# Attention block on one core: where the value heads are turned to token rows

## The chip, the cores and the metric

The kernel runs on one core of one Trainium2 chip. The metric is the device time of one execution in microseconds (us); comparisons use the median of several runs. TensorE is called PE in the profile, its weight loads PEld, VectorE DVE, ScalarE ACT, GpSimd POOL, SyncE SP.

## What is computed

A Flamingo-style gated block on 32 sequences of 64 tokens with 512 channels, all in fp32: cross-attention with 32 query heads and 8 key/value heads of 128 channels, then a gated mixture of 64 rank-8 experts. The part that the change touches is the values.

```python
q = (query @ Wq).reshape(nb, q_len, H, D).transpose(0, 2, 1, 3)      # H = 32, D = 128
k = (key @ Wk).reshape(nb, q_len, KVH, D).transpose(0, 2, 1, 3)      # KVH = 8
v = (value @ Wv).reshape(nb, q_len, KVH, D).transpose(0, 2, 1, 3)
q = q * cos + _rotate_half(q) * sin
k = k * cos + _rotate_half(k) * sin
k, v = jnp.repeat(k, GROUPS, axis=1), jnp.repeat(v, GROUPS, axis=1)  # 4 query heads for each k/v head
scores = jnp.einsum('bhqd,bhkd->bhqk', q, k) / jnp.sqrt(jnp.float32(D))
scores = jnp.where(mask == 0, jnp.float32(-1e9), scores)
x = jnp.einsum('bhqk,bhkd->bhqd', jax.nn.softmax(scores, axis=-1), v)
x = x.transpose(0, 2, 1, 3).reshape(nb, q_len, H * D)
return x @ Wo
# block: x = x + tanh(g0) * attn(layernorm(x), ctx);  x = x + tanh(g1) * experts(layernorm(x))
```

## The kernel before

The 2048 tokens are two halves of 1024. In each half an iteration treats one key/value head with its four query heads, so there are 8 iterations in a half and 16 in all (`it` 0 to 15). The first and the eighth iteration of a half are written out (`first`, `closing`), the six between them are a hardware loop on every engine. An iteration has four ticks `s` = 0 to 3: the half's 1024 tokens are two groups of 512 (`g` = `s // 2`, eight sequences each), and in each group the four query heads are two pairs (`pair` = `s % 2`). All work on an engine runs in the order in which the program lists it, and engines meet by semaphores.

Every fp32 matmul of the projections is three products of fp32r high and low parts (`three_products`, lines 1057 to 1059), four chunks of 128 channels each: a unit is 12 matmuls of 128x512 into one of three banks `proj_ps`. Units come in the order `SEQ`: Q0a Q0b K0 V0 Q1a Q1b Q2a Q2b K1 V1 Q3a Q3b, bank = position modulo 3. `ahead(s)` says which are made in tick s: [Q1a, Q1b], [Q2a, Q2b, K1, V1], [Q3a, Q3b], and in tick 3 [Q0a, Q0b, K0, V0] of the next iteration. K and Q units are rotated: ACT copies the bank with its halves swapped to `swapped` (lines 573, 574), POOL multiplies by the sine (437), DVE multiplies the bank by the cosine in place (778) and adds the two (794).

What PE does in a tick of the loop:

- scores of the group for two heads, 32 small matmuls into `soft_ps` (L1248)
- in pair 0 (ticks 0 and 2): one unit, **the turn of the values**, one unit, output projection of tiles 0 and 1 (second half of their sum, 12 matmuls in all), transposes of the probabilities into the same bank `soft_ps` (L1290), output projection of tiles 2 and 3 (24 matmuls)
- in pair 1 (ticks 1 and 3): three units, transposes of the probabilities, the V unit, first half of the sum of output tiles 0 and 1 (12 matmuls)
- probabilities times values into `attn_ps` (L1313), reading `v_tok`

Either kind of tick has 60 matmuls of 512 columns. DVE does the softmax: mask (895), maximum (897), subtraction (899), after ACT's exponential the sum (906), reciprocal (908) and scaling (910). Between them it takes the low parts of the last tick's attention output (814), later the rotations, and it adds finished output tiles from `y_ps` to `resid` (806).

A value unit V0 or V1 comes out of the projection as channels x tokens and is needed as tokens x channels. Before the change ACT copies the bank to a slot of `swapped` (`lift_values`, L580, in the tick in which the unit is made), PE turns it in four 128x128 transposes into `soft_ps` between the first two units of the next tick (`turn_values`, L1136), after DVE's mask has read the scores from that bank, and DVE copies the bank to `v_tok` (`keep_values`, L798) after it has scaled the probabilities. `bank_free` is PE's wait before it writes to a `proj_ps` bank again, `staging_free` ACT's before it writes to a slot of `swapped`.

In the first iteration of a half DVE also takes statistics of later tokens at the end of ticks 1 and 3 (`group_stats`, L729, and `moments`, L737 to L746), in the closing one it normalises them.

Of the kernel before, what the change touches and what calls it, by code (L numbers as in the profile page):

```python
# [24 lines left out]
GROUPS = HT // GROUP  # L25
GT = GROUP // P
GB = GROUP // S
PAIRS = H // KVH // 2
TICKS = PAIRS * GROUPS
EXPERTS, RANK, TOP_K, ROUTER = 64, 8, 16, 16  # L30
# [38 lines left out]
def before(u, back, opening):  # L69

    order = OPENING if opening else SEQ
    return (order[u - back], 0) if u >= back else (SEQ[u - back + PROJ], 1)


def flamingo_block(nc, x, ctx_t, mask, pos, gains, wq, wo, wkv, a_t, b_t, router_t, keys_t, rope, ident, out):
    with ExitStack() as stack:
# [202 lines left out]

        def x_cols(j, t):  # L280
            return slice((j % 2) * GROUP + t * P, (j % 2) * GROUP + (t + 1) * P)


        def boundary(half, first, closing):
# [226 lines left out]
        def _(act):  # L511
# [42 lines left out]
                for table, ps in zip([cos_t, sin_t], trig_ps[half][g]):  # L554
                    nc.scalar.copy(table[:, cols], ps[:, :]).then_inc(trig_ready, 1)

            def staging_free(u, it, opening):

                name, back = before(u, 2, opening)
                _, r, g = place(name, opening and not back)  # L560
                if opening and back:
                    return
                if r is None:
                    act.wait_ge(v_turned, (it - back) * GROUPS + g + 1)
                else:
                    act.wait_ge(rope_done, (it - back) * ROT + r + 1)

            def swap(name, it, opening=False):
                u, r, _ = place(name, opening)
                act.wait_ge(proj_done, it * PROJ + (u + 1))  # L570
                staging_free(u, it, opening)
                ps = proj_ps[u % BANKS]
                nc.scalar.copy(swapped[0:D // 2, u % 2, :], ps[D // 2:D, :])  # L573
                nc.scalar.copy(swapped[D // 2:D, u % 2, :], ps[0:D // 2, :]).then_inc(swap_done, 1)  # L574
# [15 lines left out]
            def iteration(half, it, first=False, closing=False):  # L590
                tick0 = it * TICKS
                h = half + 1 if closing else None
                ending = h == HALVES
                for s in range(TICKS):
                    g, pair = s // PAIRS, s % PAIRS
                    last = ending and s == 3
                    units = ahead(s)
                    owner = it + 1 if s == 3 else it

                    act.wait_ge(shift_done, tick0 + (s + 1))  # L600
                    nc.scalar.activation(soft[:, :, :], soft[:, :, :], ACT.Exp, scale=SM_SCALE).then_inc(exp_done, 1)
                    if last:
                        copy_route(0)
                    else:
                        swap(units[0], owner)
                    if s == 1:
                        wo_part(0, it + 1)
                    if s == 2 and not ending:
                        wq_part(0, it + 2)
                    if s == 2 and ending:  # L610
                        act.wait_ge(proj_done, it * PROJ + SEQ.index("V1") + 1)
                        router_part()
                    if s == 3 and not ending:
                        wq_part(1, it + 2)
                    if first and half == 0 and s == 0:
                        turned_hi(1, 0)
                        turned_hi(1, 1)
                    if not last:
                        swap(units[1], owner)
                    if first and half == 0 and s == 0:  # L620
                        piece_part(0, 2)
                        piece_part(0, 3)
                    tables = None
                    if closing and s == 2 and not ending:
                        tables = 0
                    if first and half == 1 and s == 0:
                        tables = 1
                    if tables is not None:
                        fill_tables(1, tables)
                    if s == 1:  # L630
                        wo_part(1, it + 1)
                    if s == 2 and not ending:
                        wkv_part(it + 2)
                    if closing and s == 0:
                        piece_part(h, 0)
                    if closing and s == 1:
                        piece_part(h, 1)
                    if s == 3 and not last:
                        swap(units[2], owner)
                    if s == 1:  # L640
                        swap(units[2], owner)
                    turning = None
                    if closing and s >= 1:
                        turning = 2 * h + s // 3, 2 if s == 2 else 0
                    if first and s == 0:
                        turning = 2 * half + 1, 2
                    if turning and tables is None:
                        turned_hi(turning[0], turning[1])
                        turned_hi(turning[0], turning[1] + 1)

                    act.wait_ge(probs_turned, tick0 + (s + 1))
                    act.wait_ge(attn_done, tick0 + s)
                    nc.scalar.copy(prob_t[:, :], soft_ps[:, :]).then_inc(probs_copied, 1)
                    if tables is not None:
                        turned_hi(turning[0], turning[1])
                        turned_hi(turning[0], turning[1] + 1)
                    if pair == 1 and not last:
                        lift_values(units[3], owner)
                    if closing and s == 3:
                        piece_part(h, 2)  # L660
                        piece_part(h, 3)
                    if last:
                        gate_exponential(0)

                    act.wait_ge(y_done, (it * GROUPS + g) * GT)
                    for b, done in enumerate([even_done, attn_done]):
                        act.wait_ge(done, tick0 + (s + 1))
                        nc.scalar.copy(o_hi_v[pair][:, b], attn_v[b]).then_inc(o_hi_ready, 1)  # L668
# [50 lines left out]
        def _(dve):  # L719
# [73 lines left out]
                        dve.wait_ge(scores_done, it * TICKS + int(name[1]))  # L793
                nc.vector.tensor_tensor(dst, proj_ps[u % BANKS][:, :], swapped[:, u % 2, :], ALU.add).then_inc(rope_done, 1)  # L794

            def keep_values(it, g):
                dve.wait_ge(v_turned, it * GROUPS + g + 1)
                nc.vector.tensor_copy(v_tok[:, g * GT:(g + 1) * GT, :].rearrange("p t d -> p (t d)"),  # L798
                                      soft_ps[:, :]).then_inc(v_copied, 1)

            def add_output(half, it, g, t):
                m = it * GROUPS + g
# [71 lines left out]
            def iteration(half, it, first=False, closing=False):  # L874
# [4 lines left out]
                for s in range(TICKS):  # L879
# [30 lines left out]
                    nc.vector.tensor_tensor(soft[:, :, :], soft[:, :, :], per_row(row_inv[:, :], S),  # L910
                                            ALU.mult).then_inc(probs_done, 1)
                    if pair == 0:
                        keep_values(it, g)
                    if start and s == 0:
                        normalise(1, 2)
                        normalise(1, 3)
# [17 lines left out]
                    if pair == 1 and not last:  # L934
                        times_cos(units[2], owner)
                        add_rotated(units[2], owner)
                    if outputs:
                        add_output(done_half, done_it, done_g, 2)
                        if tables:
                            token_lo(turning[0], turning[1])  # L940
                            token_lo(turning[0], turning[1] + 1)
                        add_output(done_half, done_it, done_g, 3)
# [111 lines left out]
        def _(pe):  # L1054
# [32 lines left out]
            def bank_free(u, it, opening):  # L1087

                name, back = before(u, BANKS, opening)
                if opening and back:  # L1090
                    return
                _, r, g = place(name, opening and not back)
                if r is None:
                    pe.wait_ge(v_lifted, (it - back) * GROUPS + g + 1)
                else:
                    pe.wait_ge(rope_done, (it - back) * ROT + r + 1)

# [30 lines left out]
                    (wq_hi[:, pair, c, d], wq_lo[:, pair, c, d], x_hi[:, c, cols], x_lo[:, c, cols])  # L1128
                    for c in range(EC)]).then_inc(proj_done, 1)

            def turn_values(it, g):
                u, _, _ = place(f"V{g}")
                pe.wait_ge(v_lifted, it * GROUPS + g + 1)
# [46 lines left out]

            def bottleneck(i):
                if i == 0:
                    pe.wait_ge(v_lifted, NIT * GROUPS)
# [34 lines left out]
            def iteration(half, it, first=False, closing=False):  # L1218
# [13 lines left out]
                for s in range(TICKS):  # L1232
# [25 lines left out]
                        turn_tile(1, 0, None)  # L1258
                        turn_tile(1, 1, None)
                    if pair == 0:  # L1260
                        turn_values(it, g)
                    if last:
                        bottleneck(0)
                    else:
# [155 lines left out]
```

## Time and profile before

| | |
|---|---|
| median of 3 runs | 1230.66 us (1230.2 to 1231.0) |
| the profiled execution | 1230.82 us, span 1229.0 us |
| TensorE clock granted | 0.998 of full |
| PE busy | 1205.4 us, 98% |
| DVE busy | 753.9 us, 61% |
| ACT busy | 483.7 us, 39% |
| POOL busy | 471.3 us, 38% |
| period of a loop iteration | 67.0 us, four ticks |

The span is what the profiler saw between the first and the last instruction; the execution's own time is 1.8 us longer. Times in rows are microseconds from the start of the span unless marked ns. In a timeline each row is one instruction, or a run of equal ones with its count, with the idle time before it and who ended that in square brackets. A row of n equal instructions shows the time from the start of the first to the end of the last.

### The profile page before, as it was taken

What the parts mean: (1) busy time and instruction counts of PE and PEld (TensorE: products, weight loads), DVE (VectorE), ACT (ScalarE), POOL (GpSimd) and SP (SyncE); (2) the same over time, 40 slices, a digit from 0 to 9 for tenths busy, and PEclk for the clock granted to TensorE, in tenths of its full rate; (3) what the DMA queues carried; (4) which work ended last, traced back from release to release, by engine and by line L of the source; (5) the groups of instructions that cost most, each with busy time, mean ns of one, the idle gap of its engine ahead of it and who ended that gap; (6) DMA issues with size and microseconds to landing.
All of it is one profiled execution on the core that took longest, in us unless ns stands there. A gap on an engine that the chain in (4) does not pass through costs nothing.

```text
span 1229.0 us, 21538 instructions
## 1 busy us (share of the span) xinstructions
PE 1205.4 (98%) x7984; PEld 991.3 (81%) x7984; DVE 753.9 (61%) x1329; ACT 483.7 (39%) x767; POOL 471.3 (38%) x278
## 2 busy tenths in 40 slices
PE   5899999999999999999999999999999999999998
PEld 4788888888888888888888888888888888888877
DVE  6867555655555656567665565655565555776654
ACT  4543434343443434355433444343434343431110
POOL 6542435343343424375343434243534334521000
PEclk9999999999999999999999999999999999999999
DMA  7410201011010101122111101010101111100001
GB/s 243 153 53 18 70 17 57 28 34 51 34 51 20 65 0 68 35 83 84 41 52 35 53 17 53 15 68 17 67 19 34 51 34 51 33 29 18 35 35 52
DMA packets 19354, 60.69 MB, mean 49 GB/s; under 512 B 2544, under 2 KB 2672, under 8 KB 19184
## 3 DMA queue, kind: packets, MB, share of 16 engines
q1 hardware_dynamic: 18080, 57.43, 13.5%
q0 software_dynamic: 768, 2.10, 0.6%
q8 instruction: 28, 0.46, 0.1%
q10 hardware_dynamic: 464, 0.60, 0.1%
q14 instruction: 14, 0.11, 0.0%
HBM read 55.92 MB, written 4.19 MB: 49 GB/s over the span
## 4 chain that ended last, share of the span: by engine, by line
PE 97%; DVE 1%; ACT 1%; DMA 1%; POOL 0%; issue 0%; SPq 0%; DVEq 0%; ACTq 0%
PE proj_ps L1057 17%; PE proj_ps L1059 16%; PE proj_ps L1058 16%; PE y_ps L1057 11%; PE y_ps L1059 11%; PE y_ps L1058 11%; PE soft_ps L1248 6%; PE attn_ps L1313 6%; PE soft_ps L1290 2%; PE soft_ps L1136 1%; PE attn_ps L1073 1%; PE soft_ps L1199 1%; DMA resid<-x_dram 1%; PE proj_ps L1177 0%; ACT x_hi L543 0%
## 5 line engine op out<-in xcount | busy, mean ns | idle before, releaser
L437 POOL TENSOR_TENSOR swapped<-swapped,sin_t 128x512 f32<-128x512 f32 x160 | 237.3, 1483 | 601.6 <-ACT swapped L574 599.8
L1057 PE MATMUL proj_ps<-x_hi,wq_hi 128*128 128x512 f32 x512 | 211.3, 413 | 0.0
L1057 PE MATMUL y_ps<-wo_hi,o_hi 128*128 128x512 f32 x512 | 202.8, 396 | 0.0
L1059 PE MATMUL proj_ps<-x_hi,wq_lo 128*128 128x512 f32 x512 | 201.4, 393 | 0.0
L1058 PE MATMUL proj_ps<-x_lo,wq_hi 128*128 128x512 f32 x512 | 200.1, 391 | 0.0
L1059 PE MATMUL y_ps<-wo_hi,o_lo 128*128 128x512 f32 x512 | 199.8, 390 | 0.0
L1058 PE MATMUL y_ps<-wo_lo,o_hi 128*128 128x512 f32 x512 | 199.7, 390 | 0.0
L806 DVE SCALAR_TENSOR_TENSOR resid<-y_ps,gate_gain,resid 128x512 f32<-128x512 f32 x128 | 95.7, 748 | 148.4 <-PE y_ps L1059 148.4
L668 ACT CAST o_hi<-attn_ps 128x512 fp32r<-128x512 f32 x128 | 68.7, 588 | 280.2 <-PE attn_ps L1313 280.2
L895 DVE TENSOR_TENSOR soft<-soft_ps,mask_bias 128x512 f32<-128x512 f32 x64 | 44.3, 692 | 163.5 <-PE soft_ps L1248 163.3
L794 DVE TENSOR_TENSOR q_rot<-proj_ps,swapped 128x512 f32<-128x512 f32 x128 | 87.9, 687 | 86.9 <-POOL swapped L437 74.8
L573 ACT COPY swapped<-proj_ps 64x512 f32<-64x512 f32 x160 | 93.3, 583 | 105.6 <-PE proj_ps L1059 105.5
L1059 PEld LDWEIGHTS proj_ps<-x_hi,wq_lo 128*128 128x128 f32 x512 | 96.2, 188 | 22.1
L1057 PEld LDWEIGHTS proj_ps<-x_hi,wq_hi 128*128 128x128 f32 x512 | 96.4, 188 | 21.4
L778 DVE TENSOR_TENSOR proj_ps<-proj_ps,cos_t 128x512 f32<-128x512 f32 x160 | 110.7, 692 | 2.9 <-ACT swapped L574 0.6
L1059 PEld LDWEIGHTS y_ps<-wo_hi,o_lo 128*128 128x128 f32 x512 | 96.2, 188 | 20.2
L1057 PEld LDWEIGHTS y_ps<-wo_hi,o_hi 128*128 128x128 f32 x512 | 96.3, 188 | 19.1 <-issue 0.4
L1058 PEld LDWEIGHTS y_ps<-wo_lo,o_hi 128*128 128x128 f32 x512 | 96.3, 188 | 18.9
L1058 PEld LDWEIGHTS proj_ps<-x_lo,wq_hi 128*128 128x128 f32 x512 | 96.8, 189 | 17.9
L1057 PE MATMUL proj_ps<-c_hi,wkv_hi 128*128 128x512 f32 x256 | 103.9, 406 | 0.0
L1059 PE MATMUL proj_ps<-c_hi,wkv_lo 128*128 128x512 f32 x256 | 100.6, 393 | 0.0
L1058 PE MATMUL proj_ps<-c_lo,wkv_hi 128*128 128x512 f32 x256 | 100.1, 391 | 0.0
(128 smaller groups left out, 1873.2 us busy)
## 6 DMA issues: line engine op xcount, KB each, us to landing
raw<-wo_dram SPq DMA_DIRECT2D x32, 512.0 KB, 3.5
raw<-wq_dram SPq DMA_DIRECT2D x30, 512.0 KB, 3.2
raw<-wkv_dram SPq DMA_DIRECT2D x15, 512.0 KB, 3.2
raw<-ctx_t_dram SPq DMA_DIRECT2D x8, 512.0 KB, 6.8
out_dram<-q_rot SPq DMA_DIRECT2D x16, 256.0 KB, 2.0
resid<-x_dram SPq DMA_DIRECT2D x4, 512.0 KB, 9.1
resid<-x_dram SPq DMA_DIRECT2D x1, 2048.0 KB, 10.2
raw<-a_t_dram SPq DMA_DIRECT2D x2, 512.0 KB, 3.5
```

The costliest lines, as they stand in the source:

```text
L437: nc.gpsimd.tensor_tensor(swapped[:, u % 2, :], swapped[:, u % 2, :], sin_t[:, g * GROUP:(g + 1) * GROUP], ALU.mult).then_inc(sin_done, 1)
L573: nc.scalar.copy(swapped[0:D // 2, u % 2, :], ps[D // 2:D, :])
L668: nc.scalar.copy(o_hi_v[pair][:, b], attn_v[b]).then_inc(o_hi_ready, 1)
L778: nc.vector.tensor_tensor(proj_ps[u % BANKS][:, :], proj_ps[u % BANKS][:, :], cos_t[:, g * GROUP:(g + 1) * GROUP], ALU.mult).then_inc(cos_ ...
L794: nc.vector.tensor_tensor(dst, proj_ps[u % BANKS][:, :], swapped[:, u % 2, :], ALU.add).then_inc(rope_done, 1)
L806: nc.vector.scalar_tensor_tensor(out=r, in0=y_ps[t % 2][:, :], scalar=gate_gain[:, 0:1], in1=r, op0=ALU.mult, op1=ALU.add).then_inc(y_adde ...
L895: nc.vector.tensor_tensor(soft_v, soft_ps[:, :], bias, ALU.add).then_inc(masked_done, 1)
L1057: nc.tensor.matmul(ps, l_hi, r_hi, start=begin and i == 0, stop=False)
L1058: nc.tensor.matmul(ps, l_hi, r_lo, start=False, stop=False)
L1059: done = nc.tensor.matmul(ps, l_lo, r_hi, start=False, stop=end and i == len(parts) - 1)
L1248: done = nc.tensor.matmul(soft_ps[head * S:(head + 1) * S, b * S:(b + 1) * S], q_rot[:, head, b * S:(b + 1) * S], k_rot[:, g * GROUP + b * ...
L1313: done = nc.tensor.matmul(attn_ps[b][:, t * P:(t + 1) * P], v_tok[rows, g * GT + t, :], prob_t[rows, t * P:(t + 1) * P], start=True, stop= ...
```

## The change

In the iterations 1 to 7 of a half for V0, and 1 to 6 for V1, the value unit takes another way. DVE turns it itself, in 16 instructions `transpose`. Each reads 32 channels (32 partitions) of the bank `proj_ps`, in them 32 tokens of each of the four tiles of 128, and writes these four blocks of 32x32 turned to 32 partitions of `v_tok`; the output's partitions change with every instruction, the input's with every fourth. They run in the tick in which the unit is made, behind the addition of the K unit. ACT's copy, PE's four transposes and DVE's copy fall away for these. V0 and V1 of the first iteration and V1 of the closing one (three in a half, the constant `TURNED`) stay as they were. PE's wait for the bank of a value unit is now on `v_copied`, which DVE signals behind the copy or behind the last of the 16.

```diff
+BLOCK = 32
+TURNED = 3
+        def turned_by_pe(name, half, first, closing):
+            if first:
+                return half * TURNED + int(name[1])
+            return half * TURNED + 2 if closing and name == "V1" else None
...
-            def staging_free(u, it, opening):
+            def staging_free(u, it, opening, turned=None):
...
+                if r is None and turned is None:
+                    name, back = before(u, 4, opening)
+                    r = place(name, opening and not back)[1]
                 if r is None:
-                    act.wait_ge(v_turned, (it - back) * GROUPS + g + 1)
+                    act.wait_ge(v_turned, turned + 1)
                 else:
                     act.wait_ge(rope_done, (it - back) * ROT + r + 1)
...
-                    if pair == 1 and not last:
+                    if s == 1 and (first or closing) or s == 3 and closing and not ending:
                         lift_values(units[3], owner)
...
+            def turn_values(name, it):
+                u, _, g = place(name)
+                dve.wait_ge(proj_done, it * PROJ + (u + 1))
+                dve.wait_ge(attn_done, it * TICKS + (g * PAIRS - 2))
+                by_block = proj_ps[u % BANKS][:, :].rearrange("p (t k j) -> p t k j", t=GT, k=4)
+                for d in range(4):
+                    for k in range(4):
+                        done = nc.vector.transpose(
+                            v_tok[k * BLOCK:(k + 1) * BLOCK, g * GT:(g + 1) * GT, d * BLOCK:(d + 1) * BLOCK],
+                            by_block[d * BLOCK:(d + 1) * BLOCK, :, k, :])
+                done.then_inc(v_copied, 1)
...
                     if pair == 0:
-                        keep_values(it, g)
+                        turned = turned_by_pe(f"V{g}", half, first, closing)
+                        if turned is not None:
+                            keep_values(g, turned)
...
                     if pair == 1 and not last:
                         times_cos(units[2], owner)
                         add_rotated(units[2], owner)
+                        if s == 1 and not (first or closing) or s == 3 and not closing:
+                            turn_values(units[3], owner)
...
-                    pe.wait_ge(v_lifted, (it - back) * GROUPS + g + 1)
+                    pe.wait_ge(v_copied, (it - back) * GROUPS + g + 1)
...
                     if pair == 0:
-                        turn_values(it, g)
+                        turned = turned_by_pe(f"V{g}", half, first, closing)
+                        if turned is not None:
+                            turn_values(it, g, turned)
```

DVE in tick 3 of the first iteration of a half, from the addition of K0 to the next mask, before the change:

```order
L794 TENSOR_TENSOR k_rot<-proj_ps,swapped 128x512 [waits scores_done,sin_done,cos_done]
L729 BN_STATS stats<-resid 128x6 [waits x_rest_landed,var_ready]
L729 BN_STATS stats<-resid 128x6 x3
L737 TENSOR_TENSOR mean<-stats 128x4 [waits normed,stats_ready]
L738 TENSOR_TENSOR gap<-stats 128x4
```

And after it:

```order
L808 TENSOR_TENSOR k_rot<-proj_ps,swapped 128x512 [waits scores_done,sin_done,cos_done]
L823 STREAM_TRANSPOSE v_tok<-proj_ps 32x4x32 [waits attn_done,proj_done]
L823 STREAM_TRANSPOSE v_tok<-proj_ps 32x4x32 x15
L743 BN_STATS stats<-resid 128x6 [waits x_rest_landed,var_ready]
L743 BN_STATS stats<-resid 128x6 x3
L751 TENSOR_TENSOR mean<-stats 128x4 [waits normed,stats_ready]
L752 TENSOR_TENSOR gap<-stats 128x4
```

The 16 transposes stand ahead of the statistics and so ahead of the next iteration's mask. DVE in ticks 1 and 2 of the loop, from the addition of K1 to the first cosine of tick 2, before the change:

```order
L794 TENSOR_TENSOR k_rot<-proj_ps,swapped 128x512 [waits scores_done,sin_done,cos_done]
L894 REGISTER_ALU
L895 TENSOR_TENSOR soft<-soft_ps,mask_bias 128x512 [waits scores_done]
...
L910 TENSOR_TENSOR soft<-soft,row_inv 128x512 [waits inv_done]
L797 REGISTER_ALU
L798 COPY v_tok<-soft_ps 128x512 [waits v_turned]
L777 REGISTER_ALU
L778 TENSOR_TENSOR proj_ps<-proj_ps,cos_t 128x512 [waits swap_done]
```

And after it:

```order
L808 TENSOR_TENSOR k_rot<-proj_ps,swapped 128x512 [waits scores_done,sin_done,cos_done]
L817 ISA
L823 STREAM_TRANSPOSE v_tok<-proj_ps 32x4x32 [waits attn_done,proj_done]
L823 STREAM_TRANSPOSE v_tok<-proj_ps 32x4x32 x15
L921 REGISTER_ALU
L922 TENSOR_TENSOR soft<-soft_ps,mask_bias 128x512 [waits scores_done]
...
L937 TENSOR_TENSOR soft<-soft,row_inv 128x512 [waits inv_done]
L791 REGISTER_ALU
L792 TENSOR_TENSOR proj_ps<-proj_ps,cos_t 128x512 [waits swap_done]
```

The copy behind the scaling (910 before, 937 after) is gone, and the 16 transposes stand ahead of the mask of tick 2.

## Rows read from the trace of the kernel before

**Rows 1.** The page: busy us, share of the span and instructions of each engine.

```profile
PE 1205.4 (98%) x7984; PEld 991.3 (81%) x7984; DVE 753.9 (61%) x1329; ACT 483.7 (39%) x767; POOL 471.3 (38%) x278
```

**Rows 2.** Who waited for whom, PE's own: us in total, times, longest.

```profile
PE attn_ps L1073 <- DVE norm L754: 15.9, 3, 15.2
PE attn_ps L1313 <- ACT prob_t L653: 3.4, 1, 3.4
```

**Rows 3.** Timeline of PE: start us, us; where ticks 1, 2, 3, 0 start.

```profile
316.22 1.15 PE L1248 MATMUL soft_ps<-k_rot,q_rot 128*64 128x64 f32 x32
...
332.73 1.15 PE L1248 MATMUL soft_ps<-k_rot,q_rot 128*64 128x64 f32 x32
...
349.72 1.15 PE L1248 MATMUL soft_ps<-k_rot,q_rot 128*64 128x64 f32 x32
...
366.23 1.15 PE L1248 MATMUL soft_ps<-k_rot,q_rot 128*64 128x64 f32 x32
```

**Rows 4.** Timeline of PE around the values' turn in tick 2.

```profile
336.46 0.39 PE L1059 MATMUL proj_ps<-x_hi,wq_lo 128*128 128x512 f32 x1
336.69 0.60 PE L1136 MATMUL soft_ps<-eye,swapped 128*128 128x128 f32 x4
337.05 0.48 PE L1057 MATMUL proj_ps<-x_hi,wq_hi 128*128 128x512 f32 x1
...
337.60 0.40 PE L1059 MATMUL proj_ps<-x_hi,wq_lo 128*128 128x512 f32 x1
```

**Rows 5.** Timeline of DVE, end of tick 1 and tick 2 of the loop.

```profile
328.53 0.69 DVE L794 TENSOR_TENSOR k_rot<-proj_ps,swapped 128x512 f32<-128x512 f32 x1
333.93 0.69 DVE L895 TENSOR_TENSOR soft<-soft_ps,mask_bias 128x512 f32<-128x512 f32 x1 [4.71 <-PE soft_ps L1248]
...
338.13 0.69 DVE L910 TENSOR_TENSOR soft<-soft,row_inv 128x512 f32<-128x512 f32 x1
338.74 0.68 DVE L798 COPY v_tok<-soft_ps 128x512 f32<-128x512 f32 x1
339.35 0.69 DVE L778 TENSOR_TENSOR proj_ps<-proj_ps,cos_t 128x512 f32<-128x512 f32 x1
```

**Rows 6.** Timeline of ACT: the lift of a value unit, tick 1.

```profile
329.10 0.59 ACT L580 COPY swapped<-proj_ps 128x512 f32<-128x512 f32 x1 [1.43 <-PE proj_ps L1059]
```

**Rows 7.** Timeline of DVE, end of tick 3 of iteration 0, then tick 0.

```profile
93.99 0.69 DVE L794 TENSOR_TENSOR k_rot<-proj_ps,swapped 128x512 f32<-128x512 f32 x1
94.60 2.46 DVE L729 BATCH_NORM_STATS2 stats<-resid 128x6 f32<-128x512 f32 x4
...
97.79 0.16 DVE L746 SCALAR_TENSOR_TENSOR var_eps<-gap,var_eps 128x4 f32<-128x4 f32 x1
99.43 0.69 DVE L895 TENSOR_TENSOR soft<-soft_ps,mask_bias 128x512 f32<-128x512 f32 x1 [1.48 <-PE soft_ps L1248]
...
101.49 1.28 DVE L814 TENSOR_TENSOR o_lo<-attn_ps,o_hi 128x512 fp32r<-128x512 f32 x2
...
103.64 0.69 DVE L910 TENSOR_TENSOR soft<-soft,row_inv 128x512 f32<-128x512 f32 x1
...
106.96 0.75 DVE L806 SCALAR_TENSOR_TENSOR resid<-y_ps,gate_gain,resid 128x512 f32<-128x512 f32 x1 [1.43 <-PE y_ps L1059]
```

**Rows 8.** Timeline of PE in the same tick 0 (first use of o_lo, then two later starts).

```profile
105.40 0.39 PE L1057 MATMUL y_ps<-wo_hi,o_hi 128*128 128x512 f32 x1
...
108.12 0.60 PE L1290 MATMUL soft_ps<-eye,soft 128*128 128x128 f32 x4
108.48 0.48 PE L1057 MATMUL y_ps<-wo_hi,o_hi 128*128 128x512 f32 x1
```

**Rows 9.** Groups of instructions by line: busy us, mean ns, idle before.

```profile
L798 DVE COPY v_tok<-soft_ps 128x512 f32<-128x512 f32 x32 | 21.8, 683 | 0.0
L830 DVE MAX8 top_b<-swapped 128x8 f32<-128x64 f32 x16 | 2.4, 212 | 0.0
```

**Rows 10.** Timeline of POOL in tick 2 of the loop.

```profile
338.21 1.77 POOL L437 TENSOR_TENSOR swapped<-swapped,sin_t 128x512 f32<-128x512 f32 x1 [7.42 <-ACT swapped L574]
```

More of the change, by code:

```diff
@@ L562, in staging_free, with swap @@
                     return
+                if r is None and turned is None:
+                    name, back = before(u, 4, opening)
+                    r = place(name, opening and not back)[1]
                 if r is None:
-                    act.wait_ge(v_turned, (it - back) * GROUPS + g + 1)
+                    act.wait_ge(v_turned, turned + 1)
                 else:
                     act.wait_ge(rope_done, (it - back) * ROT + r + 1)
-            def swap(name, it, opening=False):
+            def swap(name, it, opening=False, turned=None):
                 u, r, _ = place(name, opening)
                 act.wait_ge(proj_done, it * PROJ + (u + 1))
-                staging_free(u, it, opening)
+                staging_free(u, it, opening, turned)
                 ps = proj_ps[u % BANKS]
@@ L618, in iteration @@
                     if not last:
-                        swap(units[1], owner)
+                        swap(units[1], owner, turned=turned_by_pe(f"V{g}", half, first, closing) if pair == 0 else None)
                     if first and half == 0 and s == 0:
@@ L794, in add_rotated, with keep_values @@
                 nc.vector.tensor_tensor(dst, proj_ps[u % BANKS][:, :], swapped[:, u % 2, :], ALU.add).then_inc(rope_done, 1)
-            def keep_values(it, g):
-                dve.wait_ge(v_turned, it * GROUPS + g + 1)
+            def keep_values(g, turned):
+                dve.wait_ge(v_turned, turned + 1)
                 nc.vector.tensor_copy(v_tok[:, g * GT:(g + 1) * GT, :].rearrange("p t d -> p (t d)"),
                                       soft_ps[:, :]).then_inc(v_copied, 1)
+            def turn_values(name, it):
[9 more added lines that the diff above has]
+                done.then_inc(v_copied, 1)
             def add_output(half, it, g, t):
@@ L1129, in project_query, with turn_values @@
                     for c in range(EC)]).then_inc(proj_done, 1)
-            def turn_values(it, g):
+            def turn_values(it, g, turned):
                 u, _, _ = place(f"V{g}")
-                pe.wait_ge(v_lifted, it * GROUPS + g + 1)
+                pe.wait_ge(v_lifted, turned + 1)
                 pe.wait_ge(masked_done, it * TICKS + (g * PAIRS + 1))
@@ L1182, in bottleneck @@
                 if i == 0:
-                    pe.wait_ge(v_lifted, NIT * GROUPS)
+                    pe.wait_ge(v_copied, NIT * GROUPS)
                     pe.wait_ge(rope_done, NIT * ROT)
```

## The prediction, made before the changed kernel ran

> **What bounds the kernel now.** I read the page's first part, then PE's own waits, then the timelines of PE and DVE through one loop iteration. PE is busy for 1205.4 of 1229.0 us, DVE for 61%, ACT and POOL under 40% [rows 1]. PE's waits sum to about 20 us, of which 15.2 are one wait at the start; none in the loop is in the list [rows 2]. So the time is the length of PE's list of instructions, and another engine counts only from the point where it makes PE wait. Rows 3 give PE's list by ticks: tick 1 runs from 316.22 to 332.73, 16.51 us; tick 2 from 332.73 to 349.72, 16.99 us; tick 3 again 16.51 us.
>
> **What PE sheds.** Ticks 1 and 2 have the same scores, the same 60 wide matmuls, the same four transposes of probabilities and the same product with the values; what tick 2 has more is the turn of the values. The difference is 16.99 - 16.51 = 0.48 us [rows 3]. A second reading: the last product ahead of the turn starts at 336.46, the third behind it at 337.60 [rows 4]; at the step of 0.23 us between two wide matmuls (336.46 to 336.69) it would have started at 336.46 + 3 x 0.23 = 337.15, so the turn costs 0.45. The four are not idle filling, since PE waits for nothing there. I take 0.47. V0 is turned by DVE in 7 iterations of a half, V1 in 6: 13 turns, 26 in both halves. 26 x 0.47 = 12.2 us (11.7 to 12.5 by the two readings).
>
> **What ACT and DVE shed** is no gain in itself: ACT loses 26 copies of 0.59 us [rows 6], DVE 26 copies of 0.683 us [rows 9]. The DVE copy stands behind the scaling of the probabilities and ahead of the next cosine (338.13, 338.74, 339.35 in rows 5), so its going brings that cosine forward by 0.61 us, which I use below.
>
> **What DVE takes on.** 16 instructions of 4 x 32 = 128 columns on 32 partitions, out of PSUM. The trace has no such instruction, so I bound its cost c from both sides. Columns: 512 in 683 ns against 64 in 212 ns gives 471 / 448 = 1.05 ns a column [rows 9], so 128 columns take 683 - 384 x 1.05 = 280 ns whole. Lower bound: DVE starts independent 512-column work every 0.61 us [rows 5], less 0.403 for the 384 columns fewer: 0.207 us. Upper bound of the near ones: a block must be read before it can be written turned, 32 columns or 0.034 us more, 0.315 us. Far bound: an instruction that costs what a full copy costs, 0.683 us. I take 0.28. The 0.207 holds between neighbours that use the same partitions; here each writes to others than the one before, for which no row stands, and 0.28 is the whole length of the nearest row, the copy out of PSUM. So a turn takes DVE 16 x 0.28 = 4.5 us (3.3 to 5.0; 10.9 at the far bound), and DVE's busy time goes from 753.9 to about 753.9 + 26 x (4.5 - 0.68) = 853 us.
>
> First the row on neighbours, as above: 0.61 us from start to start for instructions 0.68 to 0.69 us long. The Trainium skill (VectorE: DVE Perf Modes, Two Vector instructions with no wait between them) states that an instruction whose input or output begins in another quadrant of 32 partitions than the last one's waits until all earlier ones have finished. No row of before shows such a pair. By that rule c is the whole length, 0.28, and the sum is the one below; without it c is 0.207 and the outer loss below is nothing, 1.8 us less in the total. The same page (The three transpose paths) gives 311 ns for 128x128 in bf16 on VectorE, and under Rules for kernel authors it sends a 128x128 transpose to TensorE; with an estimate of 0.311 us from it the total would be 1.0 us above mine.
>
> **Where it lies in the loop.** In tick 1 the V unit is ready when ACT lifts it, at 329.10 [rows 6]; DVE begins the addition of K at 328.53 and is free for the next start 0.61 later, at 329.14. The next mask starts at 333.93 after 4.71 us of idleness [rows 5]. The 16 therefore have 4.79 us; at 4.5 us the mask is on time. Were they longer, the mask would be late by 16c - 4.79, and PE still has room in the next tick. I compute that room in tick 0 of iteration 1, whose work is the same [rows 7, 8]. The earliest is o_lo: DVE ends it at 101.49 + 1.28 = 102.77, PE first reads it at 105.40, which becomes 104.93 with the turn gone; less 0.05 for the semaphore (scores end at 332.73 + 1.15 = 333.88, the mask starts at 333.93) the room is **2.1 us**. The others are wider: the probabilities are done at 103.64 + 0.69 = 104.33 and wanted at 108.12 - 0.47 = 107.65; the first output add, 0.75 us long, must start by 108.48 - 0.47 - 0.80 = 107.21 [rows 8], and the cosine ahead of it, moved forward as said, ends at 104.94. So inner ticks cost nothing up to 16c = 4.79 + 2.1, c = 0.43 us.
>
> POOL works next to the 16 in tick 1 and waits 7.42 us before its next sine [rows 10], ACT is idle for the time of its lost copy; neither queue moves a DMA. PE's new wait on `v_copied` for the bank of V1 asks in tick 3 for what DVE did before the mask of tick 2 and is long served.
>
> **The outer place.** In tick 3 of the first iteration of a half the 16 stand ahead of statistics and moments, which now fill 94.60 to 97.79 + 0.16 = 97.95, 3.35 us, with the mask at 99.43 after 1.48 us of idleness [rows 7]. With the turn ahead, the chain ends at 94.60 + 16c + 3.35, and the mask is late by 16c - 1.48: at c = 0.28 by 3.0 us. Over the room of 2.1 PE waits 0.9 us, in each half once: 1.8 us (0 at 0.207, 2 x (5.04 - 1.48 - 2.1) = 2.9 at 0.315). The wait would stand at the first L1057 of the output projection in tick 0 of the second iteration. There are 24 other turns.
>
> **Sum.** 1230.82 (the profiled execution; its span 1229.0 and 1.8 around it) - 12.2 + 1.8 = 1220.4; that execution is 0.16 above the median of 1230.66, so 1220.3 us.
>
> **Rivals.** In general the loss is 2 x (16c - 3.58) + 24 x (16c - 6.89), each only where positive.
>
> 1. *The 16 overlap* (c about 0.207). For it: the step of 0.61 under a length of 0.69 [rows 5]. Against: the change of partitions. The outer loss is gone: 1230.7 - 12.2 = 1218.5. DVE would take 3.3 us a turn.
>
> 2. *Blocks are not pipelined*, each read and then written: another 128 columns, c = 0.28 + 0.134 = 0.414. Inner ticks still hide it (mask late by 1.8, under 2.1); outer 2 x (6.62 - 3.58) = 6.1, so 1224.6. Nothing in the rows shows or excludes it.
>
> 3. *DVE becomes the bound in every turn: slower.* One mechanism: the 16 delay the mask so far that PE waits for o_lo in ticks 0 and 2. It begins at c = 0.43 and eats all the gain at c = 0.444 (2 x 3.52 + 24 x 0.21 = 12.1). At the far bound 0.683 the loss is 2 x 7.35 + 24 x 4.04 = 112, so 1330 us. For it: the instruction uses 32 of 128 lanes and nobody measured it here. Against: it has a quarter of that row's columns.
>
> 4. *The gain does not come to PE*: the 0.47 us are spent waiting for something just behind. Nearest is the output add of tile 0, which ends 0.77 us ahead of its use (106.96 + 0.75 = 107.71 against 108.48), but both move with PE. The time would be 1230.7.
>
> **Chances.** Forecast (c 0.26 to 0.33, 1219.9 to 1221.5) 0.52; rival 1 0.22; rival 2 and what lies between, 0.13; rival 3 0.08; rival 4 0.05. The range reaches over the forecast, rivals 1 and 2, with the gain's own bounds: 1218.5 - 0.3 = 1218.2 to 1224.6, which leaves out 0.13. A measurement of this kernel can tell about 0.2% (2.5 us) from no change; faster by more 0.88, within 0.04, slower by more 0.08 (rival 3).
>
> **What would show it.** Right: ticks 0 and 2 of the loop last 16.5 us like ticks 1 and 3, the period is near 66.1 instead of 67.0; DVE shows 416 transposes of about 0.28 us, start to start alike, and an idle time of a few tenths before the mask of tick 2; PE has two new waits of about 0.9 us, for DVE's L841, near 104 and 605. Wrong: transposes over 0.43 us, PE waits in every even tick, a period above 66.5, or even ticks that stay near 17.0 without a wait.

## The result

| | before | after |
|---|---|---|
| median | 1230.58 us (4 runs, 1230.2 to 1231.0) | 1223.19 us (4 runs, 1222.54 to 1223.92) |
| ratio | | 0.9937, 95% interval 0.9924 to 0.9949 |
| span of the profiled execution | 1229.0 us | 1220.7 us |
| PE busy | 1205.4 us | 1193.2 us |
| DVE busy | 753.9 us | 894.5 us |

The kernel is faster by 7.4 us, 0.6%. The forecast was 1220.3 us in a range of 1218.2 to 1224.6. The two profiled executions differ by 8.3 us in span, and not all of it is the change. In the one of before TensorE's granted clock fell to 0.50 at 48 to 50 us, in iteration 0, and in this one it stayed at 1.00; the tick that starts near 47 us lasts 18.00 us there and 16.49 here, 1.5 us by chance. The other way, this one begins its first tick 0.5 us later. Below I compare the other ticks, which neither touches.

The page of the changed kernel, as in [rows 1], and PE's own waits, as in [rows 2]:

```profile
PE 1193.2 (98%) x7880; PEld 979.3 (80%) x7880; DVE 894.5 (73%) x1719; ACT 468.7 (38%) x741; POOL 465.7 (38%) x278
```

```profile
PE attn_ps L1104 <- DVE norm L768: 15.9, 3, 15.1
PE attn_ps L1346 <- ACT prob_t L667: 3.4, 1, 3.4
PE y_ps L1088 <- DVE o_lo L841: 3.4, 2, 1.7
PE soft_ps L1279 <- DVE q_rot L808: 0.9, 1, 0.9
PE y_ps L1088 <- DVE resid L833: 0.6, 2, 0.3
```

PE is busy for 12.2 us less, and has two kinds of new waits, each twice: those with `y_ps`. The one of 0.9 us for `q_rot` is not new, though [rows 2] leaves it out. It lies ahead of the first tick, and the list of before has it too:

```profile
PE soft_ps L1248 <- DVE q_rot L794: 0.9, 1, 0.9
```

The timeline of PE, starts of ticks 1, 2, 3 and 0 of the loop, answering to [rows 3]:

```profile
314.43 1.15 PE L1279 MATMUL soft_ps<-k_rot,q_rot 128*64 128x64 f32 x32
...
330.94 1.15 PE L1279 MATMUL soft_ps<-k_rot,q_rot 128*64 128x64 f32 x32
...
347.45 1.15 PE L1279 MATMUL soft_ps<-k_rot,q_rot 128*64 128x64 f32 x32
...
363.97 1.15 PE L1279 MATMUL soft_ps<-k_rot,q_rot 128*64 128x64 f32 x32
```

Ticks of 16.51, 16.51 and 16.52 us: tick 2 has lost 16.99 - 16.51 = 0.48. In the list of all tick lengths this holds in 24 places. The other two, tick 0 of the second iteration of each half, are longer than before: 19.02 and 18.99 against 16.99. So 24 x 0.475 = 11.4 us are gained and 2.03 + 2.00 = 4.0 lost, 7.4 in all, which is the difference of the medians. Measured against 16.51, the two ticks hold back 2.51 + 2.48 = 5.0 us.

The same piece of DVE's timeline as [rows 5]:

```profile
326.73 0.69 DVE L808 TENSOR_TENSOR k_rot<-proj_ps,swapped 128x512 f32<-128x512 f32 x1
327.34 5.19 DVE L823 STREAM_TRANSPOSE v_tok<-proj_ps 32x128 f32<-32x128 f32 x16
332.57 0.69 DVE L922 TENSOR_TENSOR soft<-soft_ps,mask_bias 128x512 f32<-128x512 f32 x1
...
336.77 1.72 DVE L937 TENSOR_TENSOR soft<-soft,row_inv 128x512 f32<-128x512 f32 x1
338.41 0.69 DVE L792 TENSOR_TENSOR proj_ps<-proj_ps,cos_t 128x512 f32<-128x512 f32 x1
339.18 0.75 DVE L833 SCALAR_TENSOR_TENSOR resid<-y_ps,gate_gain,resid 128x512 f32<-128x512 f32 x1
```

The 16 take 5.2 us, 0.325 us from one start to the next. Before, the mask came 1.20 us after the tick's start (332.73 to 333.93), now 1.63 (330.94 to 332.57): late by 0.43. And the scaling of the probabilities is 1.72 us long instead of 0.69. It starts 0.12 us behind POOL's multiplication by the sine:

```profile
336.65 1.29 POOL L446 TENSOR_TENSOR swapped<-swapped,sin_t 128x512 f32<-128x512 f32 x1 [7.65 <-ACT swapped L588]
```

Before, the order was the other way: the scaling at 338.13 [rows 5], the sine at 338.21 and 1.77 us long [rows 10]. Over the kernel the scaling takes 1143 ns in the mean against 709, 27.7 us more DVE time:

```profile
L823 DVE STREAM_TRANSPOSE v_tok<-proj_ps 32x128 f32<-32x128 f32 x416 | 129.7, 312 | 5.3
L937 DVE TENSOR_TENSOR soft<-soft,row_inv 128x512 f32<-128x512 f32 x64 | 73.1, 1143 | 2.2
```

The outer place, DVE's timeline, answering to [rows 7]:

```profile
93.63 5.20 DVE L823 STREAM_TRANSPOSE v_tok<-proj_ps 32x128 f32<-32x128 f32 x16
98.85 2.47 DVE L743 BATCH_NORM_STATS2 stats<-resid 128x6 f32<-128x512 f32 x4
...
102.26 0.69 DVE L922 TENSOR_TENSOR soft<-soft_ps,mask_bias 128x512 f32<-128x512 f32 x1
...
104.35 1.29 DVE L841 TENSOR_TENSOR o_lo<-attn_ps,o_hi 128x512 fp32r<-128x512 f32 x2
...
106.50 1.68 DVE L937 TENSOR_TENSOR soft<-soft,row_inv 128x512 f32<-128x512 f32 x1
...
108.70 0.74 DVE L833 SCALAR_TENSOR_TENSOR resid<-y_ps,gate_gain,resid 128x512 f32<-128x512 f32 x1
```

and PE's in the same tick, answering to [rows 8]:

```profile
97.25 1.15 PE L1279 MATMUL soft_ps<-k_rot,q_rot 128*64 128x64 f32 x32
...
103.70 0.39 PE L1090 MATMUL proj_ps<-x_hi,wq_lo 128*128 128x512 f32 x1
105.78 0.47 PE L1088 MATMUL y_ps<-wo_hi,o_hi 128*128 128x512 f32 x1 [1.69 <-DVE o_lo L841]
...
109.49 0.50 PE L1088 MATMUL y_ps<-wo_hi,o_hi 128*128 128x512 f32 x1 [0.28 <-DVE resid L833]
...
116.27 1.15 PE L1279 MATMUL soft_ps<-k_rot,q_rot 128*64 128x64 f32 x32
```

The tick lasts from 97.25 to 116.27. The mask comes 5.01 us after the tick's start (97.25 to 102.26) where it came 1.20 after it (98.23 to 99.43): 3.8 us late. Over the room of 2.1 that is the first wait, 1.7. The second, behind the output add, the forecast did not have.

**Theory A**, after this reading: the gain came to PE in full and the shortfall lies in those two ticks alone. Within it A1 says that two things make PE wait there: the late o_lo, and a scaling that POOL's sine delays by another 1.0 us; A2 that only the first counts. **Theory B**: DVE's load costs PE a little everywhere. The experiments are all edits of the changed kernel. Experiments 2, 4, 6, 7 and 8 leave values unturned or turn them wrongly, and 9 leaves out most of a product with the sine; their output is not the reference's.

### The profile page after: what moved, and what is told of

It reads as the page before. It is cut to its first block, busy times and chain, and to the rows that moved or that the text cites. A ratio compares the mean times of both kernels' runs of the same rounds, so it can differ in the third digit from the quotient of the medians.

```text
span 1220.7 us, 21644 instructions
## 1 busy us (share of the span) xinstructions
PE 1193.2 (98%) x7880; PEld 979.3 (80%) x7880; DVE 894.5 (73%) x1719; ACT 468.7 (38%) x741; POOL 465.7 (38%) x278
## 4 chain that ended last, share of the span: by engine, by line
PE 93%; issue 3%; POOL 2%; DVE 1%; ACT 1%; DMA 1%; SPq 0%; POOLq 0%; DVEq 0%; ACTq 0%
PE proj_ps L1088 16%; PE proj_ps L1090 15%; PE proj_ps L1089 15%; PE y_ps L1088 11%; PE y_ps L1090 10%; PE y_ps L1089 10%; PE attn_ps L1346 6%; PE soft_ps L1279 5%; PE soft_ps L1323 2%; POOL swapped L446 1%; PE attn_ps L1104 1%; PE soft_ps L1230 1%; DMA resid<-x_dram 1%; POOL wq_lo L410 0%; PE proj_ps L1208 0%
## 5 line engine op out<-in xcount | busy, mean ns | idle before, releaser
L446 POOL TENSOR_TENSOR swapped<-swapped,sin_t 128x512 f32<-128x512 f32 x160 | 225.6, 1411 | 588.4 <-ACT swapped L588 586.5
L1088 PE MATMUL proj_ps<-x_hi,wq_hi 128*128 128x512 f32 x512 | 208.0, 406 | 0.0
L833 DVE SCALAR_TENSOR_TENSOR resid<-y_ps,gate_gain,resid 128x512 f32<-128x512 f32 x128 | 95.7, 748 | 106.0 <-PE y_ps L1090 105.2
L823 DVE STREAM_TRANSPOSE v_tok<-proj_ps 32x128 f32<-32x128 f32 x416 | 129.7, 312 | 5.3
L615 ACT ACTIVATE soft<-soft 128x512 f32<-128x512 f32 x64 | 40.5, 632 | 160.3 <-DVE soft L926 160.3
```

What stands on the lines that cost most here:

```text
L446: nc.gpsimd.tensor_tensor(swapped[:, u % 2, :], swapped[:, u % 2, :], sin_t[:, g * GROUP:(g + 1) * GROUP], ALU.mult).then_inc(sin_done, 1)
L823: done = nc.vector.transpose(v_tok[k * BLOCK:(k + 1) * BLOCK, g * GT:(g + 1) * GT, d * BLOCK:(d + 1) * BLOCK], by_block[d * BLOCK:(d + 1) ...
L833: nc.vector.scalar_tensor_tensor(out=r, in0=y_ps[t % 2][:, :], scalar=gate_gain[:, 0:1], in1=r, op0=ALU.mult, op1=ALU.add).then_inc(y_adde ...
L1088: nc.tensor.matmul(ps, l_hi, r_hi, start=begin and i == 0, stop=False)
```

## The experiments

**1. Statistics moved.** The statistics and moments of the second token group go from behind the transposes in tick 3 to tick 2, between the output adds, where DVE has idle times of 1.35, 1.97 and 1.43 us. Nothing is left out.

```diff
+                    early = 2 * (half + 1) + 1 if first and s == 2 else None
+                    if early is not None:
+                        group_stats(early, range(0, 2))
                     if outputs:
                         add_output(done_half, done_it, done_g, 2)
...
+                        if early is not None:
+                            group_stats(early, range(2, GT))
                         add_output(done_half, done_it, done_g, 3)
+                    if early is not None:
+                        moments(early)
...
-                    if first and pair == 1:
+                    if first and s == 1:
                         group_stats(2 * (half + 1) + g)
```

> The changed kernel with one thing moved: in the first iteration of a half the statistics and moments of the second token group stand in tick 2, in the gaps between output adds, and no longer behind the 16 transposes in tick 3. Theory A (the gain of 12.3 us came to PE in full, and 5.0 of it is given back in just two ticks, 19.02 and 18.99 us long instead of 16.51, where transposes and statistics together make the mask 3.8 us late): those two ticks fall to 16.51, no PE wait for DVE's o_lo or resid is left, median 1223.2 - 5.0 = 1218.2 us. Theory B (the shortfall against the forecast lies in DVE's load as such, spread over the loop): the DVE work is the same, so the time stays within 0.5 us of 1223.2.

Measured 1218.30 us (ratio to before 0.9900, 0.9885 to 0.9915). The tick that was 19.02 us is 16.51 now, by PE's timeline, and so is the one that was 18.99 (632.57 to 649.08); PE's waits for o_lo and resid are gone from the list:

```profile
97.44 1.15 PE L1286 MATMUL soft_ps<-k_rot,q_rot 128*64 128x64 f32 x32
...
113.95 1.15 PE L1286 MATMUL soft_ps<-k_rot,q_rot 128*64 128x64 f32 x32
```

and DVE takes the four statistics in its gaps; both output adds behind them still wait for PE (0.16 and 0.78 us), so nothing is late:

```profile
75.79 1.28 DVE L743 BATCH_NORM_STATS2 stats<-resid 128x6 f32<-128x512 f32 x2
77.22 0.75 DVE L833 SCALAR_TENSOR_TENSOR resid<-y_ps,gate_gain,resid 128x512 f32<-128x512 f32 x1 [0.16 <-PE y_ps L1097]
77.89 1.27 DVE L743 BATCH_NORM_STATS2 stats<-resid 128x6 f32<-128x512 f32 x2
79.94 0.75 DVE L833 SCALAR_TENSOR_TENSOR resid<-y_ps,gate_gain,resid 128x512 f32<-128x512 f32 x1 [0.78 <-PE y_ps L1097]
```

Theory A holds and B falls: the same DVE work, 894.0 us busy, costs PE nothing once it is not all in one tick. This version beats both kernels, by 4.9 and 12.2 us.

**2. One transpose of 16**, the floor with DVE's turn as good as free.

```diff
-                for d in range(4):
-                    for k in range(4):
+                for d in range(1):
+                    for k in range(1):
```

> The changed kernel with only the first of the 16 transposes of each turn; the other 15 blocks of the values are not turned, so the output is not the reference's. It gives the time with PE's turn gone and DVE's turn as good as free. Theory A: 1218.2 us, the same as with the statistics moved, all loop ticks 16.51 us. Theory B: clearly below the kernel with the statistics moved, since the load of 26 x 4.9 = 127 us of DVE work is gone.

Measured 1218.17 us (0.9896, 0.9881 to 0.9911), the same as in experiment 1 within the noise. 5 us of DVE work in each of 26 turns cost nothing where they fit.

**3. Both turns.** PE does four transposes again where it shed them, of the unit matrix and without ACT's and DVE's copies.

```diff
                         if turned is not None:
                             turn_values(it, g, turned)
+                        else:
+                            pe.wait_ge(masked_done, it * TICKS + (g * PAIRS + 1))
+                            for t in range(GT):
+                                nc.tensor.transpose(soft_ps[:, t * D:(t + 1) * D], eye[:, :], eye[:, :])
```

> The changed kernel with PE's four transposes kept in all 26 places (of the unit matrix into soft_ps, behind the mask as before; their result is overwritten). It measures PE's part alone. Theory A: even ticks return to 16.99 us, 26 x 0.475 = 12.35 us more, less up to 0.5 us in each of the two outer ticks where PE then comes later to its wait: 1223.2 + 12.35 - 0.95 = 1234.6 us, 4 us slower than the kernel before. Rival (PE's four transposes lie partly in time PE had spare, and the gain came from shorter chains on ACT and DVE): under 1230 us.

Measured 1234.30 us (1.0030, 1.0019 to 1.0041), 11.1 more than the changed kernel. The 24 inner even ticks are 16.99 us again, 24 x 0.475 = 11.4. One of them, and the wait that is new in PE's list:

```profile
133.54 1.15 PE L1279 MATMUL soft_ps<-k_rot,q_rot 128*64 128x64 f32 x32
...
150.53 1.15 PE L1279 MATMUL soft_ps<-k_rot,q_rot 128*64 128x64 f32 x32
```

```profile
PE soft_ps L1298 <- DVE soft L922: 3.3, 2, 1.6
```

The two outer ticks stay at 18.99 and 19.01: there PE now waits for the late mask ahead of its transposes, and no longer for o_lo or resid, so the transposes fill time in which it would else have waited. They cost their full price wherever PE does not wait: none of it was spare time.

**4. Twelve of 16.**

```diff
-                for d in range(4):
+                for d in range(3):
                     for k in range(4):
```

> The changed kernel with 12 of the 16 transposes (the last 32 channels are not turned, so the output is not the reference's): 3.9 us instead of 5.2. In the inner ticks the mask is then on time, and the scaling of the probabilities, 1.72 us long in even ticks of the changed kernel, should be 0.69 again, if its length comes from starting behind POOL's sine once the mask is late. In the two outer ticks the mask is late by 3.9 - 1.48 = 2.4 us. Theory A1 (POOL's sine gets in ahead of the late scaling and costs it 1.0 us, which reaches PE through the output add): a loss of about 1.1 us in each, 1218.2 + 2.3 = 1220.5. Theory A2 (only the o_lo room of 2.1 us counts): 0.3 us in each, 1218.9.

Measured 1220.39 us (0.9916, 0.9903 to 0.9930); A1 said 1220.5, A2 1218.9. The two outer ticks are 17.70 and 17.68 us. PE's waits, and a timeline of DVE and then POOL in tick 2 of the loop, where the mask is now on time:

```profile
PE y_ps L1088 <- DVE o_lo L841: 0.6, 2, 0.3
PE y_ps L1088 <- DVE resid L833: 0.6, 2, 0.3
```

```profile
331.81 0.69 DVE L922 TENSOR_TENSOR soft<-soft_ps,mask_bias 128x512 f32<-128x512 f32 x1 [0.93 <-PE soft_ps L1279]
...
336.02 0.69 DVE L937 TENSOR_TENSOR soft<-soft,row_inv 128x512 f32<-128x512 f32 x1
```

```profile
336.10 1.76 POOL L446 TENSOR_TENSOR swapped<-swapped,sin_t 128x512 f32<-128x512 f32 x1 [7.42 <-ACT swapped L588]
```

DVE's scaling begins 0.08 us ahead of POOL's sine, is 0.69 long, and it is the sine that takes 1.76 instead of 1.29. In the changed kernel the order is the other way (the sine at 336.65, the scaling at 336.77), and so is the delay. In the two outer ticks, where the mask is still late, the scaling is still long.

**5. Twenty-four transposes.** There are eight more, into a spare tile, ahead of the 16, so that every turn goes over its room.

```diff
+                for i in range(8):
+                    nc.vector.transpose(spare[(i % 4) * BLOCK:(i % 4 + 1) * BLOCK, i // 4],
+                                        by_block[(i // 4) * BLOCK:(i // 4 + 1) * BLOCK, :, i % 4, :])
                 for d in range(4):
```

> The changed kernel with 24 transposes in each turn instead of 16 (eight more, into a spare tile): 24 x 0.325 = 7.8 us. It moves every inner turn over its room. The mask is late by 7.8 - 4.79 = 3.0 us in the 24 inner ticks, by 7.8 - 1.48 = 6.3 in the two outer ones. Theory A1 (room of 2.1 us at o_lo, then another stall at the output add, since the late scaling also waits 1.0 us for POOL's sine): 0.9 + 0.8 and some 0.2 of restart, 1.9 us in an inner tick, about 5 in an outer: 1218.2 + 46 + 10 = 1274 us. Theory A2 (only the room at o_lo): 24 x 0.9 + 2 x 4.2 = 30 us, 1248. If the forecast's room of 2.1 us is wrong and larger, below 1240.

Measured 1275.04 us (1.0359, 1.0342 to 1.0376). Inner ticks are 18.20 to 18.39 us, some 1.76 over 16.51, by the two waits of A1 (rows of the first such tick of PE):

```profile
146.84 0.47 PE L1092 MATMUL y_ps<-wo_hi,o_hi 128*128 128x512 f32 x1 [0.88 <-DVE o_lo L845]
...
150.59 0.50 PE L1092 MATMUL y_ps<-wo_hi,o_hi 128*128 128x512 f32 x1 [0.34 <-DVE resid L837]
```

The room of 2.1 us is confirmed (mask late by 3.0, wait 0.9). The outer ticks, 23.72 and 23.57, are 7.2 and 7.1 over and not 5; why is told under the hardware below.

**6 to 8. The price of one transpose.** Three versions show whether neighbours overlap: 8 with the same partitions, 16 whose output moves, 8 whose input moves.

```diff
-                for d in range(4):
-                    for k in range(4):
-                        done = nc.vector.transpose(
-                            v_tok[k * BLOCK:(k + 1) * BLOCK, g * GT:(g + 1) * GT, d * BLOCK:(d + 1) * BLOCK],
-                            by_block[d * BLOCK:(d + 1) * BLOCK, :, k, :])
+                for i in range(8):
+                    dst = spare[0:BLOCK, i] if i < 4 else v_tok[
+                        0:BLOCK, g * GT:(g + 1) * GT, (i - 4) * BLOCK:(i - 3) * BLOCK]
+                    done = nc.vector.transpose(dst, by_block[0:BLOCK, :, i % 4, :])
```

> 8 transposes of the same shape, all reading partitions 0 to 31 and all writing partitions 0 to 31 (the values are not turned, so the output is not the reference's). Theory H (an instruction whose partitions differ from the last one's starts only when that one has finished; with the same partitions they overlap like other DVE work, 0.61 from start to start at a length of 0.69): 0.24 us from start to start at a length of 0.31, the 8 in about 2.0 us. Rival K (a transpose is never overlapped, whatever its partitions): 0.325, the 8 in 2.6 us.

```diff
                         done = nc.vector.transpose(
                             v_tok[k * BLOCK:(k + 1) * BLOCK, g * GT:(g + 1) * GT, d * BLOCK:(d + 1) * BLOCK],
-                            by_block[d * BLOCK:(d + 1) * BLOCK, :, k, :])
+                            by_block[0:BLOCK, :, k, :])
```

> 16 transposes that all read partitions 0 to 31 and write to other partitions with every instruction (the values are turned wrongly, so the output is not the reference's). Theory H: 0.325 from start to start, 5.2 us as in the changed kernel, since the output's partitions alone hold it. If only a change of the input's partitions held it: 0.24 us, 3.9 us for the 16.

As experiment 6, with `by_block[(i % 4) * BLOCK:(i % 4 + 1) * BLOCK, :, i % 4, :]` as input:

> 8 transposes that all write partitions 0 to 31 and read other partitions with every instruction (the values are not turned, so the output is not the reference's). Theory H: 0.325 from start to start, 2.6 us for the 8, since the input's partitions alone hold it too. If only the output's did: 0.24, about 2.0 us.

DVE's timeline in tick 1 of the loop, experiments 6, 7 and 8:

```profile
326.12 0.89 DVE L825 STREAM_TRANSPOSE spare<-proj_ps 32x128 f32<-32x128 f32 x4
326.94 0.86 DVE L825 STREAM_TRANSPOSE v_tok<-proj_ps 32x128 f32<-32x128 f32 x4
```

```profile
328.67 5.10 DVE L823 STREAM_TRANSPOSE v_tok<-proj_ps 32x128 f32<-32x128 f32 x16
```

```profile
326.29 1.27 DVE L825 STREAM_TRANSPOSE spare<-proj_ps 32x128 f32<-32x128 f32 x4
327.57 1.28 DVE L825 STREAM_TRANSPOSE v_tok<-proj_ps 32x128 f32<-32x128 f32 x4
```

With the same partitions four start within 326.94 - 326.12 = 0.82 us, 0.205 each, at a length of 0.261. With the output moving it is 5.10 / 16 = 0.32, with the input moving (327.57 - 326.29) / 4 = 0.32. Theory H (neighbours with other partitions do not overlap) holds and K (transposes never overlap) falls; a move on either side is enough. Expected for the overlapped case were 0.24 and a length of 0.31; both are shorter. The times, one each and of no weight here, were 1218.8, 1223.8 and 1219.0.

**9. No sine.** POOL multiplies 8 of 512 columns (`cols`) for the first Q unit of even ticks.

```diff
-                        times_sin(units[0], owner)
+                        times_sin(units[0], owner, cols=GROUP if s % 2 else 8)
```

> The changed kernel, in which POOL multiplies only 8 of the 512 columns of the first Q unit of every even tick by the sine (the output is not the reference's). All else is as in the changed kernel, DVE's mask as late. Theory A1 (the scaling is 1.72 us long there because POOL's sine runs at that moment): it is 0.69 us long again in all even ticks of the loop, the second PE wait of the outer ticks, the one for DVE's resid, is gone, and only the one for o_lo is left: 2 x 0.5 = 1.0 us less, 1222.2 us. Rival (the scaling is long since DVE itself is behind, whatever POOL does): it stays at 1.7 us and the time at 1223.2.

Measured 1222.03 us (0.9930, 0.9917 to 0.9944). The mask is as late as in the changed kernel, the scaling is short in all 64 ticks, and PE's wait for resid is gone while that for o_lo stays:

```profile
L937 DVE TENSOR_TENSOR soft<-soft,row_inv 128x512 f32<-128x512 f32 x64 | 44.3, 692 | 2.2
```

```profile
PE y_ps L1088 <- DVE o_lo L841: 3.4, 2, 1.7
```

The outer ticks are 18.47 and 18.46 us: 1.96 over 16.51 by o_lo, and the sine's share in the changed kernel is 19.02 - 18.47 = 0.55 each. That splits the 5.0 us: 3.9 late o_lo, 1.1 POOL.

## Why the prediction came out as it did

**What PE sheds** held: 12.2 us forecast; 24 ticks lost 0.475 us each, experiment 2 gives 12.3 for all 26 (1230.47 - 1218.17), and experiment 3 gives the 24 back. The argument that a PE without waits has no spare time was right.

**The price c** was mis-sized: 0.28 taken, 0.315 given as the end of the near bounds, 0.325 measured. It lies outside my near bounds by 0.01. The choice of the whole length over the overlapped step (rival 1) was right, and for the reason given: neighbours that change partitions do not overlap. The length itself is 0.311, and the forecast put nothing for the 0.014 between one that ends and the next. Rival 1's own price was exact, 0.207 by the rows and 0.205 in experiment 6, only that its condition does not hold here. The Trainium skill (VectorE: DVE Perf Modes, Two Vector instructions with no wait between them) says that an instruction whose input or output begins in another quadrant of 32 partitions starts only when every earlier one has finished; the runs agree, 0.32 against 0.205. The Trainium skill (VectorE: DVE Perf Modes, The three transpose paths) gives 311 ns for a VectorE transpose of 128x128 in bf16; the median of one of 32x128 in fp32 is 311 ns here, and 261 ns where neighbours keep their partitions. The Trainium skill (VectorE: DVE Perf Modes, Rules for kernel authors) sends a 128x128 transpose to TensorE if it may end in PSUM. This kernel does better the other way, since TensorE is its bound: PE's four cost 0.475 us of the time, DVE's 16 cost 5.2 us of DVE and, in experiment 1, nothing of the time.

DVE's busy time was forecast at 853 us and is 894.5. The longer transposes are 13 of the difference (416 x 0.032), the scalings behind POOL's sine 27.7, for which the forecast had no term.

**The loop** was right in its outcome and not in its picture. Inner ticks cost nothing. But the mask was to be on time, and is 0.43 late; with c = 0.325 the forecast's own 16c - 4.79 gives 0.41. That lateness is what puts the scaling behind the sine in the inner ticks too; PE has room enough there.

**The outer place** was named rightly, instruction and tick, and forecast at 1.8 us for both halves. (Its time in the second half was not: the wait stands at 643 us and not near 605, which is in the first iteration of that half.) Three things make it 5.0. With the measured c, 16c - 1.48 = 3.7 us (3.8 measured) and the wait over the room of 2.1 is 1.7 each instead of 0.9: 1.6 us more for both. The wait costs PE more than its idle time: 1.96 a tick by experiment 9 for a row of 1.69, since idle time is counted from the end of the modelled 0.39 us of the last matmul, whose successor else starts 0.23 behind its start, and the first one behind the wait takes 0.31 to the next instead of 0.23 (105.78 to 106.09). That is 0.5 for both. The rest, 1.1 us, is the step that failed: "**The others are wider**", on the room of the output add. It took DVE's instructions at their lengths in rows of before. But being late brings the scaling behind POOL's sine, which costs it 1.0 us, and the room, 107.21 - 104.94 = 2.3, shrinks to 1.3. DVE is then 3.8 us late and PE itself 1.9, and the 1.9 between them no longer fit. Experiment 9 takes the sine away, and this wait goes.

**The sum** is so 12.3 - 5.0 = 7.3 against 12.2 - 1.8 = 10.4. The result lies outside the forecast's own band (1219.9 to 1221.5, chance 0.52). The range held it by its upper part, which was reserved for rival 2 (unpipelined blocks, 1224.6) and what lies between, with a chance of 0.13. Rival 2 itself is false, since the transposes take 0.325 and not 0.414; the time got there another way, and that the range held was luck as far as the loss goes. **Rival 3** did not occur at 16 transposes, and its mechanism is real: at 24 the kernel is 3.6% slower. Its price was low, since the rule 24 x (16c - 6.89) has only the first of the two waits: at 16c = 7.8 it gives 0.9 for an inner tick where 1.76 were measured. **Rival 4** is refuted by experiment 3. **What would show it**: ticks of 16.5 and a period of 66.1 were there; transposes of 0.28, an idle time ahead of the mask of tick 2, and new waits of 0.9 us were not; the two for L841 are 1.7 us, and two for L833 came besides.

## What to carry to other kernels

Where one engine is the bound, work can be moved off it even at ten times its length, as here, as long as each place that receives it has the idle time. Add up the receiver's work from one deadline to the next, in the rare iterations above all: here two ticks of 64 gave back 40% of the gain, and moving 3.35 us of unrelated work freed them. Compute each room with the lengths that instructions have when they are late, and ask which engine then gets ahead of them. The busy share over the whole kernel does not tell: the same DVE work, 73% to 74% of the span, was free in one arrangement (experiment 1) and cost 5.0 us in the other.

## What the runs showed of the hardware

- DVE and POOL delayed each other, both in instructions with two inputs in SBUF: the one that started first ran at its length, and the other took longer. DVE's scaling took 0.69 us when 0.08 ahead of POOL's sine and 1.72 when 0.12 behind it; the sine 1.76 and 1.29. 28 of the 64 scalings are long in the changed kernel, among them all 26 with a late mask, and one of 64 in the kernel before. That costs DVE 27.7 us, and it reaches PE in two ticks. With the sine cut to 8 columns it is gone.
- A transpose of 32x128 in fp32 out of PSUM is 0.261 us long and 0.205 from the next when neighbours keep their partitions, 0.31 and 0.32 when either side moves (experiments 6, 7 and 8).
- In experiment 5 PE waited 4.23 us in each outer tick. In the first, its clock was at half speed (1.2 GHz) behind that, by PE's timeline and the granted clock of a window (its third number from the end, 0.50):

```profile
109.96 0.77 PE L1092 MATMUL y_ps<-wo_hi,o_hi 128*128 128x512 f32 x1 [4.23 <-DVE o_lo L845]
110.52 0.63 PE L1093 MATMUL y_ps<-wo_lo,o_hi 128*128 128x512 f32 x1
110.95 0.63 PE L1094 MATMUL y_ps<-wo_hi,o_lo 128*128 128x512 f32 x1
```

```profile
110.00:114.00 4.00, 4.00 (x10) 3.13 (x11) 3.93 (x6) 1.63 (x3) 2.97 (x2) 0.50 0.02 4
```

Twelve matmuls then stood 0.43 us apart instead of 0.23, 2.4 us more, the part of the 7.2 that the expectation of 5 lacked. The wait thus cost more than its own length. Behind the wait of 1.7 us in the changed kernel the clock stayed at 2.4 GHz (granted 1.00 over 106 to 108 us, the matmuls 0.23 apart).
